# Slots' values multiplied for both batches together; last two combining steps add x2 on TensorE

## The diff under test

`attend` no longer runs batch 0 by itself between the last tiles. Both batches' columns are multiplied at once with each block of d_Wv, after batch 1 is there; the first of the two gaps is filled with five products of the identity, the second is left out. In combining, the last two steps (14 and 15) no longer add x2 on DVE: PE adds it in the output banks, by a product with the identity ahead of `project_out`, and DVE's statistics, ACT and the last scaling read the banks. In DVE's order the scores of step 15 are taken a step earlier, ahead of the factors of step 12, and the denominators of step 15 come ahead of the residual of step 13; ACT writes the rows of steps 12 and 13 one step later, behind the softmax work of the next steps.

```diff
@@ -1322,10 +1322,9 @@
             turn_slots(pe, LAST - 1)
             slot_scores(pe, LAST, 1)
             weigh_tokens(pe, LAST - 1, 0)
-            slots["attend"](pe, 0, (0, 1))
+            slots["keep_busy"](pe, 5)
             turn_slots(pe, LAST)
             weigh_tokens(pe, LAST, 1)
-            slots["attend"](pe, 0, (2, 3))
             slots["turn_tokens"](pe, 1)
             slots["multiply"](pe)
             combine["start"](pe, slots)
@@ -1782,17 +1781,16 @@
                 last = nc.tensor.transpose(bank[i][:, k * P:(k + 1) * P], hold["z"][:, b, m, k * P:(k + 1) * P], hold["ident"][:])
             last.then_inc(s["slots_pe"], 1)
 
-    def attend(pe, b, groups):
+    def attend(pe):
 
         half = HG * SLOTS
-        for g in groups:
-            if b == 1 and g >= 2:
+        for g in range(GROUPS):
+            pe.wait_ge(s["znT_done"], 3)
+            if g >= 2:
                 pe.wait_ge(s["znT_last"], 1)
-            else:
-                pe.wait_ge(s["znT_done"], 2 * b + g // 2 + 1)
             for k in range(KC):
-                last = nc.tensor.matmul(AO[:, (g * BATCH + b) * half:(g * BATCH + b + 1) * half], dwv[:, k, g * P:(g + 1) * P],
-                                        znT[:, k, b, g * half:(g + 1) * half], start=(k == 0), stop=(k == KC - 1))
+                last = nc.tensor.matmul(AO[:, g * BATCH * half:(g + 1) * BATCH * half], dwv[:, k, g * P:(g + 1) * P],
+                                        znT[:, k, :, g * half:(g + 1) * half], start=(k == 0), stop=(k == KC - 1))
         return last
 
     def output_rows(pe, g, q, lhs, start, stop):
@@ -1809,7 +1807,7 @@
                 output_rows(pe, g, q, dbvb[:, g, :], g == 0, False)
 
     def multiply(pe):
-        attend(pe, 1, range(GROUPS)).then_inc(s["slots_pe"], 1)
+        attend(pe).then_inc(s["slots_pe"], 1)
         keep_busy(pe, 3)
         pe.wait_ge(s["aoT_act"], 1)
         pe.wait_ge(s["rows_dve"], AOT_DONE)
...
@@ -2084,12 +2082,27 @@
                 last = nc.tensor.transpose(TURNED[u][:, at:at + P], pr[u][:, j, m * P:(m + 1) * P], hold["ident"][:])
         last.then_inc(s["pr_turned"], 1)
 
+    def at_end(i):
+        return isinstance(i, int) and i >= LAST - 1
+
+    def add_tokens(pe, i, u):
+
+        pe.wait_ge(x2_in[u], 16 * (i // 2 + 1))
+        pe.wait_ge(s["res_done"], i - 1)
+        for j in range(T2):
+            nc.tensor.matmul(OUT[u][j][:], hold["ident"][:], x2[u][:, j, :], start=True, stop=False)
+
+    def sums(i, u, j):
+        return OUT[u][j][:] if at_end(i) else xr[u][:, j, :]
+
     def project_out(pe, i, u, b):
+        if at_end(i):
+            add_tokens(pe, i, u)
         pe.wait_ge(s["prT_done"], i + 1)
         wait_later(pe, s["res_done"], i - 1)
         for j in range(T2):
             for m in range(SM):
-                last = nc.tensor.matmul(OUT[u][j][:], prT[u][:, j, m, :], hold["vo"][:, b, m, :], start=(m == 0), stop=(m == SM - 1))
+                last = nc.tensor.matmul(OUT[u][j][:], prT[u][:, j, m, :], hold["vo"][:, b, m, :], start=(m == 0 and not at_end(i)), stop=(m == SM - 1))
             last.then_inc(s["o_done"], 1)
 
 
@@ -2110,8 +2123,14 @@
         nc.vector.reciprocal(rden[u][:], den[:]).then_inc(s["rden_done"], 1)
 
     def residual(dve, i, u, half):
+        wait_later(dve, s["out_done"], i - 1)
+        if at_end(i):
+            for j in range(T2):
+                dve.wait_ge(s["o_done"], T2 * i + j + 1)
+                last = nc.vector.bn_stats(stats[u][:, j, 0:6], sums(i, u, j))
+            last.then_inc(s["ln_step"], 1)
+            return
         dve.wait_ge(x2_in[u], 16 * (half + 1))
-        wait_later(dve, s["out_done"], i - 1)
         for j in range(T2):
             dve.wait_ge(s["o_done"], T2 * i + j + 1)
             last = nc.vector.tensor_tensor(xr[u][:, j, :], OUT[u][j][:], x2[u][:, j, :], ALU.add)
@@ -2127,7 +2146,7 @@
     def scale_last(dve, u):
         dve.wait_ge(s["stats_done"], STEPS)
         dve.wait_ge(stored[u], 16 * (STEPS // 2 - 1))
-        nc.vector.tensor_scalar(out[u][:, 1, :], xr[u][:, 1, :], stats[u][:, 1, 6:7], stats[u][:, 1, 9:10], ALU.subtract, ALU.mult).then_inc(s["last_done"], 1)
+        nc.vector.tensor_scalar(out[u][:, 1, :], sums(LAST, u, 1), stats[u][:, 1, 6:7], stats[u][:, 1, 9:10], ALU.subtract, ALU.mult).then_inc(s["last_done"], 1)
 
     def exponents(act, i, u):
         act.wait_ge(s["shifted"], i + 1)
@@ -2142,7 +2161,7 @@
         act.wait_ge(s["stats_done"], i + 1)
         wait_later(act, stored[u], 16 * half)
         for j in range(T2 if not (isinstance(i, int) and i == LAST) else 1):
-            last = nc.scalar.activation(out[u][:, j, :], xr[u][:, j, :], ACT.Identity, bias=stats[u][:, j, 11:12], scale=stats[u][:, j, 9:10])
+            last = nc.scalar.activation(out[u][:, j, :], sums(i, u, j), ACT.Identity, bias=stats[u][:, j, 11:12], scale=stats[u][:, j, 9:10])
         last.then_inc(s["out_done"], 1)
 
 
@@ -2229,7 +2248,10 @@
                 exponents(act, i + 2, u)
             if ahead(i, 1):
                 take_turned(act, i + 1, 1 - u)
-            normalise(act, i, u, half)
+            if isinstance(i, int) and LAST - 2 <= i <= LAST - 1:
+                normalise(act, i - 1, 1 - u, (i - 1) // 2)
+            if not (isinstance(i, int) and LAST - 3 <= i <= LAST - 2):
+                normalise(act, i, u, half)
         steps(act, step)
 
     def normalise_all(dve, slots):
@@ -2242,11 +2264,15 @@
         slots["take_values"](dve, 1)
 
         def step(i, u, half, seq):
-            if ahead(i, 2):
+            if ahead(i, 2) and not (isinstance(i, int) and i == LAST - 2):
                 take_scores(dve, i + 2, u, seq(2))
+            if isinstance(i, int) and i == LAST - 2:
+                denominators(dve, i + 2, u)
             residual(dve, i, u, half)
+            if isinstance(i, int) and i == LAST - 3:
+                denominators(dve, i + 2, u)
+                take_scores(dve, i + 3, 1 - u, seq(3))
             if isinstance(i, int) and LAST - 3 <= i <= LAST - 2:
-                denominators(dve, i + 2, u)
                 factors(dve, i, u)
                 return
             factors(dve, i, u)
```

More of the change, by code:

```diff
@@ L2014, in expert_parts @@
     return dict(fetch_extra=fetch_extra, fetch_rows=fetch_rows, fetch_biases=fetch_biases, stream=stream, spread_bias=spread_bias, constants=constants,
-                clear=clear, turn_tokens=turn_tokens, attend=attend, output_bias=output_bias, multiply=multiply, value_outputs=value_outputs,
+                clear=clear, turn_tokens=turn_tokens, output_bias=output_bias, multiply=multiply, value_outputs=value_outputs,
                 take_tokens=take_tokens, activate=activate_all, invert_sums=invert_sums, divide_tokens=divide_tokens, divide_earlier=divide_earlier,
```

## The program it belongs to

```python
q = broadcast_to(slot_query, (2, 16, 512))
o = q + mha(q, x, x, d_Wq, d_bq, d_Wk, d_bk, d_Wv, d_bv, d_Wo, d_bo)    # slots attend to the tokens
h = layernorm(o, e_ln_g, e_ln_b)                                        # one slot for each expert
y = (silu(h @ e_W1 + e_b1) * silu(h @ e_Wg + e_bg)) @ e_W2 + e_b2       # 16 experts, F = 2048
o = o + y
out = mha(x, o, o, c_Wq, c_bq, c_Wk, c_bk, c_Wv, c_bv, c_Wo, c_bo)      # tokens attend to the slots: "combining"
return layernorm(x + out)                                               # x is x2 of the kernel
```

## Where the time went without the edit

| | before |
|---|---|
| time, median of 3 runs | 1540.76 us (1538.75 to 1542.17) |
| time of the profiled execution | 1540.43 us |
| its span in the profile | 1538.7 us |
| busy share of the span: PE, DVE, ACT, POOL | 90%, 52%, 29%, 14% |
| chain that ended last: PE, DMA, DVE, issue, ACT | 48%, 22%, 18%, 4%, 3% |
| DMA rate in slices 26 to 35 of 40 (962 to 1346 us), GB/s | 415 427 423 427 427 425 426 428 426 424 |

### Its profile

One profiled execution on the slowest core, in us unless ns is written; L12 is line 12 of the kernel. 1 busy time (PEld: TensorE's weight loads), 2 busy tenths in 40 slices (PEclk: granted clock), 3 DMA queues, 4 the chain that ended last, 5 costly groups with the idle time before them and its releaser, 6 DMA issues.

```text
span 1538.7 us, 26503 instructions
## 1 busy us (share of the span) xinstructions
PE 1379.2 (90%) x10081; PEld 863.3 (56%) x10081; DVE 804.3 (52%) x2172; ACT 444.8 (29%) x934; POOL 217.1 (14%) x181
## 2 busy tenths in 40 slices
PE   8899999999999999999999999876676777679996
PEld 4677777777667777777777766211111111127663
DVE  1656676777787767677776764100000000005998
ACT  2334334334144444444444442000000000002332
POOL 1111110011031212112121211000000000001221
PEclk9899999999999999999999999998888787889999
DMA  9443133132212341144111146999999999994664
GB/s 352 155 131 95 57 97 97 43 95 83 83 35 83 101 167 41 51 163 158 56 41 61 41 155 228 415 427 423 427 427 425 426 428 426 424 421 155 205 205 137
DMA packets 74860, 309.31 MB, mean 201 GB/s; under 512 B 8907, under 2 KB 14155, under 8 KB 56984
## 3 DMA queue, kind: packets, MB, share of 16 engines
q1 hardware_dynamic: 72344, 293.49, 49.6%
q10 hardware_dynamic: 2432, 14.68, 2.7%
HBM read 274.33 MB, written 33.82 MB: 200 GB/s over the span
## 4 chain that ended last, share of the span: by engine, by line
PE 48%; DMA 22%; DVE 18%; issue 4%; ACT 3%; POOL 0%; DVEq 0%; ACTq 0%; POOLq 0%
DMA all_ring<-in_e_Wg 22%; PE mix_bank L968 7%; PE mix_bank L1007 6%; PE mix_bank L177 5%; PE mix_bank L1036 4%; PE mix_bank L1056 3%; PE mix_scores L1612 3%; PE mix_scores L988 3%; DVE all_ring L247 3%; PE mix_scores L981 2%; PE mix_bank L997 2%; DVE all_space L2117 1%; PE mix_bank L1028 1%; DVE all_ring L602 1%; PE mix_scores L1633 1%
## 5 line engine op out<-in xcount | busy, mean ns | idle before, releaser
L1612 PE MATMUL mix_scores<-all_ring,all_space 128*32 128x512 f32 x960 | 148.2, 718 | 83.8 <-DMA all_ring<-in_e_Wg 41.8
L1660 DVE TENSOR_TENSOR all_space<-all_space 128x512 f32<-128x512 f32 x16 | 11.1, 694 | 381.4 <-ACT all_space L1669 381.4
L177 PE MATMUL mix_bank<-all_ring,all_space 128*128 128x256 f32 x672 | 156.8, 387 | 3.4 <-POOL all_ring L1473 3.4
L177 PEld LDWEIGHTS mix_bank<-all_ring,all_space 128*128 128x128 f32 x672 | 126.7, 192 | 29.9 <-issue 9.0
L1669 ACT ACTIVATE all_space<-mix_scores 128x512 f32<-128x512 f32 x32 | 19.1, 597 | 409.3 <-PE mix_scores L1619 409.3
L1612 PEld LDWEIGHTS mix_scores<-all_ring,all_space 128*32 128x32 f32 x960 | 30.7, 120 | 184.3 <-DMA all_ring<-in_e_Wg 70.8
L1189 POOL TENSOR_TENSOR all_space<-all_space 128x1232 f32<-128x1232 f32 x32 | 72.2, 2257 | 395.8 <-DVE all_space L1151 395.8
L1633 PE MATMUL mix_scores<-all_ring,all_space 128*32 128x512 f32 x496 | 113.9, 714 | 11.4 <-DVE all_space L1663 11.0
L968 PE MATMUL mix_bank<-all_space 128*128 128x128 f32 x1024 | 119.8, 275 | 0.0
L968 PEld LDWEIGHTS mix_bank<-all_space 128*128 128x128 f32 x1024 | 116.9, 192 | 0.7 <-issue 0.5
L1007 PE MATMUL mix_bank<-all_space 128*128 128x512 f32 x256 | 115.3, 593 | 0.3 <-ACT all_space L1072 0.3
(11 more groups left out here) (301 smaller groups left out, 2238.9 us busy)
## 6 DMA issues: line engine op xcount, KB each, us to landing
all_ring<-in_e_W SPq DMA_DIRECT2D x55, 2048.0 KB, 24.7
all_ring<-in_e_Wg SPq DMA_DIRECT2D x29, 2048.0 KB, 26.5
all_ring<-in_e_W ACTq DMA_DIRECT2D x5, 2048.0 KB, 9.4
all_ring<-in_xT SPq DMA_DIRECT2D x8, 1024.0 KB, 8.8
all_ring<-scratch_rates SPq DMA_DIRECT2D x64, 128.0 KB, 4.1
all_z<-in_x SPq DMA_DIRECT2D x16, 512.0 KB, 3.9
all_space<-scratch_x SPq DMA_DIRECT2D x32, 256.0 KB, 2.8
scratch_x<-all_space SPq DMA_DIRECT2D x32, 256.0 KB, 2.0
```

The costliest lines, as they stand in the source:

```text
L177: last = nc.tensor.matmul(bank[:, i * BT:(i + 1) * BT], hold["win"][:, k, m * P:(m + 1) * P], hold["xT"][b % 2][:, k, :], start=(k == 0), ...
L1612: last = nc.tensor.matmul(bank[w][q * ROWS:(q + 1) * ROWS, :], hm[u][:, k, :], weights[k % 2][:, q * FQ:(q + 1) * FQ], start=(k == 0), sto ...
```

## On the chip

New time over old: 0.9973, so close to no change.

| | before | after |
|---|---|---|
| time, median of 20 runs | 1540.45 us | 1537.73 us (1534.79 to 1543.44) |
| ratio to before, 95% interval | 1 | 0.9973 (0.9961 to 0.9985) |
| time of the profiled execution, its span | 1540.43, 1538.7 us | 1536.38, 1534.7 us |

A forecast was written before the change was run, and what follows sets the result against it. Both places were taken to lie on the chain that ended last: PE at the slots' end, DVE at combining's end. Gains of 2.1 and 2.2 us sum to 4.3, giving 1536.4 us; range from the parts and earlier runs' scatter, 3.4 us.

The forecast's parts named there:

- the slots' part: End of the slots' attention, ahead of the expert weights' stream: removing batch 0's separate products from PE's way gains about 2.1 us.
- the shorter fill: Slots' end on PE: a fill of 10 instructions in place of 16 brings the turn about 0.65 us earlier.
- batch 0's second product gone: Slots' end: this product held back the turning of batch 1's tokens until 940.7; now PE turns them by 939.9.
- the joint product: Slots' end on PE: starts at 939.9, not 942.0, and costs no more than batch 1 alone (3.74 against 3.79 us).
- the stream of weights: Expert weights behind the slots' attention, 415 to 428 GB/s, refills waiting for PE: PE's gain should move the whole stream.
- The end of combining: From 1507 to DVE's last factor at 1534.7, DVE busy without a gap: a gain of about 2.2 us.
- The step that failed: End of combining: two additions of 1.29 us, 2.6 us in all, leave DVE for PE, which waits there.
- waiting for step 15's scores: End of combining: DVE reaches these scores at about 1511.95, PE ends them only at 1512.45; 0.5 us given back.
- reading the banks: End of combining: reading banks instead of SBUF costs or gives back 0.1 to 0.2 us.
- The way to a slower time: PE gaps ahead of the slots' joint product lower its clock: some 6 us more, ending at about 1542.5 us.

## Review

### Why the prediction was right in its sum and wrong in one of its two halves

**The main cause of the gain is the slots' part.** From the last tile's output product to the first product of expert 0 the time fell from 34.07 to 31.97 us, 2.10 us; 2.1 had been forecast. With this part alone the stretch was 31.97 us again and the kernel took 1537.76 us against 1540.28 (ratio 0.9985, 0.9966 to 1.0005). The steps held: the shorter fill let the last weights be turned 0.64 us earlier (0.65 had been forecast, the fill keeping 10/16 of 1.73 us); with batch 0's second product gone, PE turned batch 1's tokens when DVE delivered them; and the joint product cost 3.83 us with 128 columns where batch 1 alone cost 3.79 with 64, so batch 0's product became free. What PE gained here, the stream of weights behind it passed on: from the first product of expert 0 to the last gate product of the experts it was 416.30 us before, 416.22 with the slots' part alone and 416.61 in the changed kernel. The interval of the kernel with this part alone still holds 1, but the lowest times say the same: 1534.79 us for the changed kernel and 1534.74 with the slots' part alone, against 1537.93 before and 1537.87 with combining's part alone (of 20, 12, 33 and 12 runs).

**The end of combining was forecast to gain 2.2 us and gained nothing.** Its stretch, from DVE's scores of step 14 to ACT's last row, took 27.83 us against 27.65, and the kernel with this part alone took 1540.39 us against 1540.28 (ratio 1.0004, 0.9990 to 1.0018). The step that failed is the one that moves the two additions of x2 from DVE to PE, "which waits there": it counted two additions of 1.29 us off DVE and took PE's idle time as room for them, without asking when their operand comes. The old addition stood behind the last product, and x2 had time until then: its load was issued 11.2 us ahead. The new one stands ahead of that product, and x2 of step 15 shares its buffer with step 13: its load is issued only when DVE is through with step 13's addition, and takes 4.5 us. PE turned step 15's softmax, then idled 2.2 us for the load, and came out of that idle time with a lowered clock: the addition took 3.11 us where 1.88 is its time at full speed, the product behind it 4.21 instead of 3.60. DVE, 2.6 us lighter, waited 1.82 and 0.95 us for that product. Step 14's addition, which did not wait for its load, took 1.88 us and was followed by a product of 3.60.

Two changes of the kernel show that this is the cause. With x2 of step 15 loaded into a buffer that is free earlier, the stretch fell to 24.88 us, 2.77 us below the kernel before, and the kernel took 1534.90 us against 1540.28 (ratio 0.9970, 0.9957 to 0.9983). With the load left late but PE kept busy until it landed, the stretch was 25.88 us: of the 2.95 us by which the late load lengthened the end (27.83 against 24.88), about 1.7 were the clock and 1.25 the wait. The stretches show this; the kernels' times as a whole, with intervals 4 to 5 us wide, do not tell these two kernels from the changed one. So the move of the addition was sound, and more than its forecast size: 2.58 us of additions and 0.79 us of a DVE stall behind POOL (below) left, 0.54 us of waiting for step 15's scores came, as had been forecast with 0.5; that makes 2.83 us, and the stretch fell by 2.77, so reading the banks, put at 0.1 to 0.2 us either way, cost next to nothing.

**Why the sum still fitted: by luck.** 2.1 us are the slots' part. The ratio says 4.2, with an interval from 2.3 to 6.0; the medians differ by 2.7. Between the two profiles there is another 1.33 us in the stretch of the experts, where the last gate product ran at the lower clock before (granted clock 0.53) and at full speed after. In the profiles, three of the four kernels with the slots' part had it at full speed, and the fourth and both kernels without that part (the one before among them) had it slow; whether the earlier start causes this or chance does is open, no run was made for it. So the total of 4.3 us (1540.76 less it is 1536.46, put down as 1536.4) was met by one of its two terms, by a term that it did not have, as far as single profiles show, and within the scatter of the times; it does not bear out the other term.

**The way to a slower time** that had been named, PE's gaps at the slots' end lowering its clock, did not come: the granted clock was 1.00 in all stretches from 918 to 953 us. It came at the other place, where it had not been looked for.

### What to carry to other kernels

When an addition is moved from behind a product to ahead of it, its operand is needed earlier by at least the length of that product: follow the operand's load back to what frees its buffer before counting the idle engine as room. A load into a shared buffer near a kernel's end should go to any buffer that is already dead. For overlapping transfers with compute the Trainium skill, "DMA: Bandwidth & Descriptors", section "Rules for kernel authors", advises to issue a transfer early and to wait for it late. The runs here agree: a load of 4.7 us was hidden with no idle time of PE once it was issued 11.7 us ahead of its use.

### What the runs showed of the hardware

A short idle time of PE lowered its clock in one place and not in another. In the changed kernel 2.23 us of idle time were followed by a granted clock of 0.63; in the kernel before, the last product followed 2.64 us of idle time and ran at a granted clock of 1.00. By its timeline:

```profile
1525.92 3.70 PE L2092 MATMUL mix_scores<-all_space 128*128 128x512 f32 x8 [2.64 <-ACT all_space L2139]
```

The same is seen between two like products of the experts in the changed kernel, the first at a granted clock of 1.00 behind the longer gap, the second at 0.55 behind the shorter one:

```profile
1358.46 1.92 PE L1611 MATMUL mix_scores<-all_ring,all_space 128*32 128x512 f32 x16 [2.88 <-DMA all_ring<-in_e_W]
...
1363.35 3.40 PE L1611 MATMUL mix_scores<-all_ring,all_space 128*32 128x512 f32 x16 [1.97 <-DMA all_ring<-in_e_Wg]
```

So the length of the gap alone did not decide. What PE did before the gaps was not held equal, and no run separated what does decide.

A small DVE operation took six times its usual time beside POOL. In the kernel before, by its timeline:

```profile
1520.38 1.06 POOL L2157 TENSOR_TENSOR all_space<-all_space 128x512 f32<-128x512 f32 x1 [2.43 <-DVE all_space L2110]
1520.50 0.95 DVE L620 TENSOR_TENSOR all_space<-all_space 128x2 f32<-128x2 f32 x1
```

and in the changed kernel, with POOL idle:

```profile
1517.00 0.16 DVE L620 TENSOR_TENSOR all_space<-all_space 128x2 f32<-128x2 f32 x1
```

In the kernel before, it ended when POOL's operation ended (1521.45 and 1521.44). The Trainium skill, "SBUF — State Buffer", section "SBUF: two separate sides", says that a DVE operation with two SBUF inputs and a POOL operation that reads SBUF share a pair of ports as an exclusive lock, which whichever starts first holds for its whole instruction. The trace agrees: POOL started 0.12 us ahead, and DVE took 0.95 us against 0.16. The new order of DVE's work met this once in the last four steps where the old one met it twice, which is the 0.79 us above.
